# Two attention layers written out batch by batch, with two batches interleaved on every engine

## The diff under test

Both loops are written out for the eight batches, and every engine takes steps of batch b and of batch b-1 alternately, so that there are nine turns, the first and the last with one batch only. Values that the interleaving keeps alive longer get other PSUM banks. In the linear layer the mixed values and the transpose back share bank 6, and k.v and the last projection share bank 5; the projections keep banks 0 to 2. In the window layer the scores of three tiles lie side by side in banks 3 and 4, the transposed probabilities go to 5 and 6, the result to 7, and the transpose of the next normalised batch to 2. The ninth normalisation is gone from both layers, and the counts of the shared semaphores are corrected for it (`ln_base`). No arithmetic is left out or added for the eight real batches.

```diff
+UNROLLED = (L3A, L1A, )
...
-        n = b + 9 * self.ln_pos[pos]
+        n = b + self.ln_base[pos]
...
+    base, used, h_base = k.ln_base[pos], 8 * k.ln_pos[pos], 8 * (pos + 1)
+    KVQ = (1, 2, 0)
 
     def pe(eng):
-        def batch(b, half):
-            eng.wait_ge(k.ln_xT, b + 9 * k.ln_pos[pos] + 1)
-            eng.wait_ge(k.h_done, b + 8 * (pos + 1))
-            for j in range(3):
-                eng.matmul(ps[:, j, 0:L], w[:, j * D:(j + 1) * D], k.xT[:, half, 0:L], start=True, stop=True).then_inc(projected, 1)
-            for j in range(2):
-                eng.wait_ge(relued, 3 * b + 2 + j)
-                for t in range(T3):
-                    m = eng.transpose(ps[0:ROWS[t], 3 + j, t * D:(t + 1) * D], xs[:, 1 + j, t * P:t * P + ROWS[t]], k.ident[:])
-                    if j == 0 and t == 0:
-                        m.then_inc(k.xT_used, 1)
-                m.then_inc(turned, 1)
-            k.ln_transpose(eng, pos, b + 1, 1 - half)
+        def project(b, n):
+            if n == 0:
+                eng.wait_ge(k.ln_xT, b + base + 1)
+            if b:
+                eng.wait_ge(relued, 3 * (b - 1) + n + 1)
+            m = eng.matmul(ps[:, n, 0:L], w[:, KVQ[n] * D:(KVQ[n] + 1) * D], k.xT[:, b % 2, 0:L], start=True, stop=True)
+            m.then_inc(projected, 1)
+
+        def turn(b, n):
+            eng.wait_ge(relued, 3 * b + n + 1)
+            if b:
+                eng.wait_ge(copied, 2 * (b - 1) + n + 1)
+            for t in range(T3):
+                m = eng.transpose(ps[0:ROWS[t], 3 + n, t * D:(t + 1) * D], xs[:, KVQ[n], t * P:t * P + ROWS[t]], k.ident[:])
+                if n == 0 and t == 0:
+                    m.then_inc(k.xT_used, 1)
+            m.then_inc(turned, 1)
+
+        def outer(b):
             eng.wait_ge(copied, 2 * b + 2)
+            if b:
+                eng.wait_ge(last_relu, b)
             for t in range(T3):
                 m = eng.matmul(ps[:, 5, 0:D], kv[0:ROWS[t], 0, t, :], kv[0:ROWS[t], 1, t, :], start=(t == 0), stop=(t == T3 - 1))
             m.then_inc(kv_done, 1)
+
+        def mix(b):
             eng.wait_ge(masked, b + 1)
+            eng.wait_ge(relued, 3 * b + 3)
+            if b:
+                eng.wait_ge(k.h_done, h_base + b)
             eng.matmul(ps[:, 6, 0:L], mixed, xs[:, 0, 0:L], start=True, stop=True).then_inc(mixed_q, 1)
+
+        def project_out(b):
             eng.wait_ge(mixed_relu, b + 1)
+            eng.wait_ge(masked, b + 1)
+            eng.matmul(ps[:, 5, 0:L], w[:, 3 * D:4 * D], o[:, 0:L], start=True, stop=True).then_inc(last, 1)
+
+        def turn_back(b):
             eng.wait_ge(last_relu, b + 1)
+            eng.wait_ge(mixed_relu, b + 1)
             for t in range(T3):
+                m = eng.transpose(ps[0:ROWS[t], 6, t * D:(t + 1) * D], proj[:, t * P:t * P + ROWS[t]], k.ident[:])
             m.then_inc(back, 1)
         k.weights_ready(eng, key)
+        eng.wait_ge(k.h_done, h_base)
         k.ln_transpose(eng, pos, 0, 0)
+        for b in range(B + 1):
+            if b < B:
+                project(b, 0)
+            if b:
+                mix(b - 1)
+            if b < B:
+                project(b, 1)
+            if b:
+                project_out(b - 1)
+            if b < B:
+                project(b, 2)
+                turn(b, 0)
+            if b + 1 < B:
+                k.ln_transpose(eng, pos, b + 1, 1 - b % 2)
+            if b:
+                turn_back(b - 1)
+            if b < B:
+                turn(b, 1)
+                outer(b)
     def act(eng):
...
+        for b in range(B + 1):
+            if b < B:
+                rectify(b, 0)
+            if b:
+                rectify_mixed(b - 1)
+            if b < B:
+                rectify(b, 1)
+            if b:
+                rectify_out(b - 1)
+            if b < B:
+                rectify(b, 2)
+            if b + 1 < B:
+                k.ln_copy(eng, pos, b + 1, 1 - b % 2, b + used)
     def dve(eng):
...
+        for b in range(B + 1):
+            if b + 1 < B:
+                k.ln_stats(eng, pos, b + 1, 1 - b % 2)
+                k.ln_apply(eng, pos, b + 1, 1 - b % 2)
+            if b < B:
+                copy_turned(b, 0)
+            if b:
+                add(b - 1)
+            if b < B:
+                copy_turned(b, 1)
+                mask(b)
     def pool(eng):
...
+        for b in range(1, B):
+            k.ln_power(eng, pos, b, b % 2)
...
@@ window_attention @@
+    base, used, h_base = k.ln_base[pos], 8 * k.ln_pos[pos], 8 * (pos + 1)
+
+    scores = ps[:, 3:5, :].rearrange("p b c -> p (b c)")[:, 0:T3 * 2 * P].rearrange("p (t c) -> p t c", t=T3)
+    PLACES = [(0, 5, 1, 0), (1, 5, 2, 0), (0, 6, 0, 1), (1, 6, 1, 1), (2, 6, 2, 1)]
     def pe(eng):
+        def project(b):
+            eng.wait_ge(k.ln_xT, b + base + 1)
+            if b:
+                eng.wait_ge(copied, 2 * b)
             for j in range(2):
+                eng.matmul(ps[:, j, 0:LP], w[:, j * D:(j + 1) * D], k.xT[:, b % 2, :], start=True, stop=True).then_inc(projected, 1)
+
+        def score(b):
             eng.wait_ge(copied, 2 * b + 2)
+            if b:
+                eng.wait_ge(exped, 3 * b)
             for t in range(T3):
+                m = eng.matmul(scores[:, t, :], qT[:, t * P:(t + 1) * P], kT[:, t * P:(t + 2) * P], start=True, stop=False)
                 if t == 0:
                     m.then_inc(k.xT_used, 1)
+                m = eng.matmul(scores[:, t, P:2 * P], ident, mask, start=False, stop=True)
             m.then_inc(scored, 1)
+
+        def transpose_next(b):
+            if b >= 2:
+                eng.wait_ge(vcopied, b - 1)
+            k.ln_transpose(eng, pos, b, b % 2, bank=2)
+
+        def values(b):
+            eng.wait_ge(k.ln_xT, base + min(b + 2, B))
+            if b:
+                eng.wait_ge(vcopied, b)
             for t in range(T3):
                 m = eng.matmul(ps[:, 2, t * D:(t + 1) * D], kT[:, (t + 1) * P:(t + 2) * P], w[:, 2 * D:3 * D], start=True, stop=True)
             m.then_inc(vproj, 1)
+
+        def turn(b):
+            if b:
+                eng.wait_ge(turned_copied, 2 * b)
+            for n, (at, bank, t, side) in enumerate(PLACES):
                 eng.wait_ge(exped, 3 * b + 1 + t)
+                m = eng.transpose(ps[:, bank, at * P:(at + 1) * P], probs[:, t, side * P:(side + 1) * P], k.ident[:])
                 if n in (1, 4):
                     m.then_inc(turned, 1)
+
+        def mix(b):
             eng.wait_ge(turned_copied, 2 * b + 2)
             eng.wait_ge(vcopied, b + 1)
+            eng.wait_ge(k.h_done, b + h_base)
             for t in range(T3):
                 r = ROWS[t]
                 if t > 0:
+                    eng.matmul(ps[0:r, 7, t * D:(t + 1) * D], pT[:, t - 1, 0:r], vo[:, t - 1, :], start=True, stop=False)
+                m = eng.matmul(ps[0:r, 7, t * D:(t + 1) * D], pT[:, 2 + t, 0:r], vo[:, t, :], start=(t == 0), stop=True)
             m.then_inc(mixed, 1)
         k.weights_ready(eng, key)
+        eng.wait_ge(k.h_done, h_base)
+        transpose_next(0)
         eng.wait_ge(set_up, 3)
+        for b in range(B + 1):
+            if b < B:
+                project(b)
+            if b:
+                turn(b - 1)
+            if b < B:
+                score(b)
+            if b + 1 < B:
+                transpose_next(b + 1)
+            if b:
+                mix(b - 1)
+            if b < B:
+                values(b)
     def act(eng):
+        def copy_q(b):
             eng.wait_ge(projected, 2 * b + 1)
+            if b:
+                eng.wait_ge(scored, b)
             eng.copy(qT, ps[:, 0, 0:LP]).then_inc(copied, 1)
+
+        def copy_turned(b):
+            eng.wait_ge(turned, 2 * b + 2)
+            if b:
+                eng.wait_ge(mixed, b)
+            eng.copy(pT[:, 2:5, :], ps[:, 6, 0:LP].rearrange("p (t q) -> p t q", t=T3)).then_inc(turned_copied, 1)
+
+        def exponent(b):
+            eng.wait_ge(maxed, 2 * b + 2)
+            if b:
+                eng.wait_ge(turned, 2 * b)
+                eng.wait_ge(inverted, b)
             for t in range(T3):
+                eng.activation(probs[:, t, :], scores[:, t, :], ACT.Exp, bias=bias[:, t:t + 1], scale=scale,
                                accum_out=sums[:, t:t + 1]).then_inc(exped, 1)
+
+        eng.wait_ge(k.h_done, h_base)
+        k.ln_copy(eng, pos, 0, 0, used, bank=2)
+        for b in range(B + 1):
+            if b < B:
+                copy_q(b)
+            if b:
+                copy_turned(b - 1)
+            if b + 1 < B:
+                k.ln_copy(eng, pos, b + 1, 1 - b % 2, b + used, bank=2)
+            if b < B:
+                exponent(b)
     def dve(eng):
+        def copy_k(b):
             eng.wait_ge(projected, 2 * b + 2)
+            if b:
+                eng.wait_ge(vproj, b)
             eng.tensor_copy(kT[:, P:], ps[:, 1, 0:LP]).then_inc(copied, 1)
+
+        def copy_turned(b):
             eng.wait_ge(exped, 3 * b + 3)
```

(159 more changed lines are left out.)

36 lines of the change are left out of this document (1 added, 35 removed).

## What the kernel has to compute

```python
h = _L0_tok_ref(x, ...)
h = h + _L0_attn_ref(_layernorm(h), ...);  h = h + _L0_ffn_ref(_layernorm(h), ...)
h = h + _L1_attn_ref(_layernorm(h), ...);  h = h + _L1_ffn_ref(_layernorm(h), ...)
h = h + _L2_attn_ref(_layernorm(h), ...);  h = h + _L2_ffn_ref(_layernorm(h), ...)
h = h + _L3_attn_ref(_layernorm(h), ...);  h = h + _L3_ffn_ref(_layernorm(h), ...)

# second attention (windows of 128 tokens, each looks at itself and the one before)
q, k, v = split(x @ w_qkv.T)              # v is not used: the keys serve as values
k2 = v2 = concat(previous window of k, this window of k)
attn = softmax(where(mask, -big, q @ k2.T * scale))
out = (attn @ v2) @ w_out.T + b_out

# fourth attention (linear, 8 heads of 16)
q, k, v = (relu(batchnorm(x @ w.T + b)) for each of q, k, v)
attn = (q @ k.T) * 0.125                  # no softmax, so k.T @ v can be formed first
out = relu(attn @ v)
return relu(batchnorm(out @ p_w.T + p_b))
```

## Baseline

| | before |
|---|---|
| time, median of 3 runs | 2972.97 us (2968.45 to 2974.53) |
| the profiled execution: its time, its span | 2977.57 us, 2975.8 us |
| TensorE busy | 2300.8 us (77%) |
| VectorE busy | 1371.9 us (46%) |
| ScalarE busy | 891.3 us (30%) |
| GpSimd busy | 656.3 us (22%) |
| mean granted TensorE clock | 0.823 of full |
| chain that ended last | PE 53%, issue 20%, DVE 9%, POOL 7%, ACT 3%, DMA 2% |
| projections of the first batch, window attention | begin at 1475.75 us |
| last mixing matmuls, window attention | begin at 1565.5 us |
| projections of the first batch, linear attention | begin at 2617.52 us |
| last additions to `h`, linear attention | begin at 2735.9 us |

### Profiler output for the unedited kernel

The page is one execution under the profiler, slowest core; times in us unless marked ns, Lnnn a source line. Parts: engine busy times, 40 slices in busy tenths (PEclk is TensorE's granted clock), DMA queues, the critical chain, the costliest instruction groups (busy, mean ns, idle before and its releaser), DMA issues.

```text
span 2975.8 us, 68014 instructions
## 1 busy us (share of the span) xinstructions
PE 2300.8 (77%) x24518; PEld 1712.5 (58%) x24518; DVE 1371.9 (46%) x4144; ACT 891.3 (30%) x2192; POOL 656.3 (22%) x649
## 2 busy tenths in 40 slices
PE   4888888888888865999373891889987599465796
PEld 2777777777777764666253671444443466332685
DVE  4556555565565546556454353332324233323434
ACT  3343343334433321222120330233131144121252
POOL 1211221121112214211313333000000502300534
PEclk6999999899999985555585895999998599765698
DMA  8000000000000003121300222000000112100132
GB/s 239 2 3 3 3 3 3 3 3 4 3 3 3 3 2 110 54 58 54 113 28 17 80 71 75 1 0 0 0 0 0 49 50 58 39 0 0 45 99 71
DMA packets 115706, 100.41 MB, mean 34 GB/s; under 512 B 15113, under 2 KB 106401, under 8 KB 114145
## 3 DMA queue, kind: packets, MB, share of 16 engines
q1 hardware_dynamic: 99010, 71.64, 7.9%
q0 software_dynamic: 16384, 24.47, 3.0%
HBM read 54.74 MB, written 41.20 MB: 32 GB/s over the span
## 4 chain that ended last, share of the span: by engine, by line
PE 53%; issue 20%; DVE 9%; POOL 7%; ACT 3%; DMA 2%; POOLq 1%; DVEq 0%; ACTq 0%; SPq 0%
PE psum L841 8%; PE psum L857 6%; PE psum L1554 5%; PE psum L1534 4%; PE psum L1885 4%; PE psum L849 4%; PE psum L837 3%; PE psum L1788 3%; POOL routed_x L1177 2%; PE psum L836 2%; PE psum L1563 2%; POOL scratch L1187 2%; PE psum L819 1%; POOL scratch L2268 1%; PE psum L798 1%
## 5 line engine op out<-in xcount | busy, mean ns | idle before, releaser
L1788 PE MATMUL psum<-w_l 64*64 64x64 f32 (+1 forms) x13824 | 498.5, 226 | 73.2 <-DVE w_l L2222 29.0
L1788 PEld LDWEIGHTS psum<-w_l 64*64 64x64 f32 x13824 | 461.4, 138 | 121.7 <-issue 104.2
L1187 POOL DMA_INDIRECT scratch<-routed_y,scratch x192 | 197.9, 1031 | 533.6 <-DMA routed_y<-scratch 350.0
L841 PE MATMUL psum<-w_l,scratch 128*128 x620 | 252.1, 521 | 0.8 <-ACT scratch L900 0.8
L857 PE MATMUL psum<-w_l,scratch 128*128 (+3 forms) x1540 | 248.8, 295 | 0.0
L1177 POOL DMA_INDIRECT routed_x<-scratch x192 | 199.8, 1041 | 157.7 <-DVE scratch L1018 100.4
L857 PEld LDWEIGHTS psum<-w_l,scratch 128*128 128x128 f32 (+1 forms) x1540 | 224.8, 213 | 0.6 <-ACT scratch L920 0.4
L1042 DVE TENSOR_TENSOR scratch<-scratch,psum 128x256 f32<-128x256 f32 (+1 forms) x148 | 78.8, 533 | 239.9 <-ACT scratch L907 239.5
L2055 ACT COPY w_l<-psum 128x512 f32<-128x512 f32 (+1 forms) x240 | 130.1, 542 | 182.8 <-PE psum L1788 182.5
L849 PEld LDWEIGHTS psum<-ident,scratch 128*128 128x128 f32 (+1 forms) x770 | 101.7, 143 | 120.0 <-issue 104.7
L1885 PE MATMUL psum<-scratch 128*128 128x128 f32 x768 | 124.2, 338 | 57.7 <-issue 24.3
(11 more groups left out here) (319 smaller groups left out, 4172.8 us busy)
## 6 DMA issues: line engine op xcount, KB each, us to landing
scratch<-routed_x SPq DMA_DIRECT2D x60, 256.0 KB, 3.2
routed_y<-scratch SPq DMA_DIRECT2D x60, 256.0 KB, 2.4
routed_x<-zeros SPq DMA_DIRECT2D x1, 4992.0 KB, 20.4
routed_y<-zeros SPq DMA_DIRECT2D x1, 4992.0 KB, 37.7
w_l<-in_l1f_w SPq DMA_DIRECT2D x2, 2048.0 KB, 14.0
w_l<-in_l2f_w SPq DMA_DIRECT2D x1, 4096.0 KB, 17.8
routed_x<-scratch POOLq DMA_INDIRECT x192, 2.3
scratch<-routed_y,scratch POOLq DMA_INDIRECT x192, 2.6
```

Of the source, the lines that this page charges most:

```text
L841: m = eng.matmul(ps[:, hid_bank(i, p), 0:F], x, w[:, p * F:(p + 1) * F], start=True, stop=True)
L1187: eng.indirect_dma_start(got[0:r, slot, c, :], None, k.y_dram, bass.IndirectOffsetOnAxis(at[0:r, gr, t % GT, c:c + 1], 0)).then_inc(k.gath ...
L1788: m = eng.matmul(out(p)[h], lhsT(p)[h], rhs(p)[h], start=start, stop=stop)
```

## Expected

Both layers were taken as bound by handovers that leave TensorE idle. Linear 118 to 75 us (gain 43) and window 91 to 70 us (gain 21) made 64 us, so 2909 us, range 2885 to 2936 us (8 times in 10).

## Timing with the edit

The kernel now needs 2.8% less time.

The changed kernel takes 2889.3 us in the median of 4 runs (2886.68 to 2892.71), against 2972.03 us for the kernel before (2968.45 to 2974.53, 4 runs). The ratio is 0.9723, with a 95% interval of 0.9706 to 0.974: 82.7 us less. The profiled execution took 2887.46 us, its span (first to last instruction) is 2885.8 us.

The account below looks back on a forecast made before the run.

Parts of the forecast that it names:

- the kind of bound: Both layers: each batch is a chain of handovers with TensorE idle between links; the other batch's matmuls fill the pauses.
- the longest pause: Linear layer: the prediction named TensorE's pauses as waits for h, the mask and the ReLUs, without a size for each.
- the stall that stays: Each turn on TensorE: 1.0 us for copies before the outer product in the linear layer, 0.5 us in the window layer.
- TensorE's own work: Per batch at full clock: 10.6 x 0.63 = 6.7 us in the linear layer, 7.5 x 0.87 = 6.5 us in the window layer.
- the clock: TensorE's granted clock, expected near 0.9 in both layers; if the linear layer kept 0.63, 2935 us in all.
- fill and drain: First and last turns of each layer: 8 us a layer on top of eight turns.
- the ninth normalisation: Both layers: removing it gives next to nothing, as it lay in the pauses.
- The way to a slower time: Both layers: fetching written-out instructions stalls each of 18 turns by about 4.5 us, giving 2990 us; slower had chance 0.03.

## Looking back

### Why the prediction was right, and where its sizes were off

**The main cause.** The two layers became 94.8 us shorter in the traces (118.7 to 58.2 us and 91.1 to 56.8 us) because two batches are interleaved on every engine: TensorE works on one batch while VectorE and ScalarE finish the step that the other waits for, and, being dense, its work is granted the full clock. With all of the change but the interleaving, the two stretches took 88.2 and 86.7 us, and the whole kernel 0.9905 of the time before, where the changed kernel has 0.9678 to 0.9723. So about 60 us of the 95 (174.9 - 115.0) need the interleaving, and 35 come without it, by traces of one execution each. The medians of whole kernels give the same picture: of 95.7 us, 31.5 came with everything but the interleaving (2979.95 to 2948.48 us), and 64.2 with it (to 2884.27 us, measured in the same session with the ninth normalisation put back, which changed nothing that could be measured).

**The same gain split by clock.** With idle matmuls in TensorE's pauses and no other change, the linear stretch fell from 118.7 to 89.8 us, as its granted clock rose from 0.63 to 0.98: 29 us by the clock alone, after what the idle matmuls cost themselves. The changed kernel without interleaving, with idle matmuls too, took 77.7 us, another 12 us less. This code has no wait for `h`, projects the keys first, is written out, skips the ninth normalisation and has 12 idle matmuls a batch in place of 15; how the 12 us divide among these is not shown. The interleaving at equal clock took it from there to 58.2 us: 19.5 us. In the window layer everything but the interleaving brought 4.4 us (91.1 to 86.7 us), idle matmuls in that code 8.4 us (to 78.3 us, the clock from 0.83 to 0.96), and the interleaving at equal clock 21.5 us (to 56.8 us). The shares hang on the order in which the parts are taken; in the changed kernel it is the interleaving and not idle work that holds the clock up. The Trainium skill describes such behaviour on the page "TensorE: Matmul & The Clock Gate", in the section "A second HAM failure mode: psum-queue depth-cycling", for a bf16 kernel that cycles through PSUM banks (HAM is the page's name for the unit that sets the clock): short idle times between groups of matmuls, coming often enough, make the clock swing between its two levels. The traces of this float32 kernel agree: no pause of the old linear layer was longer than 1.5 us, and its clock still went between 1.2 and 2.4 GHz in every batch.

**Right: the kind of bound.** The prediction said that the old layers were chains of handovers with TensorE waiting in between, and that the other batch's matmuls would fill the waits. The waits in front of the mixing product (0.4 us), the output projection (0.6 us), the transposes back (0.8 us) and the next projections (0.9 us) of the linear layer are gone from its steady turns, each of them.

**Missed: the longest pause.** It named the waits for `h`, for the mask and for the ReLUs. The trace of the kernel before has a longer one in the linear layer, for the normalised values of the next batch (total, times, longest, in us):

```profile
PE psum L232 <- DVE xn L222: 11.9, 8, 1.5
PE psum L1257 <- ACT scratch L1269: 6.0, 8, 0.8
PE psum L1238 <- DVE h L1303: 5.9, 7, 0.9
PE psum L1254 <- ACT scratch L1278: 4.6, 8, 0.6
PE psum L1252 <- DVE scratch L1299: 3.1, 8, 0.4
```

It is 11.9 of the 34 us that TensorE was idle there, and in the window layer the same wait is 14.6 of 27 us. The sum did not suffer, since it took all pauses but one small stall as filled, and they were: in the changed kernel TensorE no longer waits for these values in either layer.

**Right: the stall that stays.** It said 1.0 us a turn of the linear layer for the copies before the outer product; 0.98 us was measured, and nothing else holds TensorE in a steady turn of that layer. In the window layer it said 0.5 us; a turn is 39.6 / 6 = 6.6 us with 35.73 / 6 = 5.95 us busy, so 0.65 us.

**Too small a gain: TensorE's own work.** The prediction took the work of a linear batch at full clock as busy time times mean clock, 10.6 x 0.63 = 6.7 us. The measured work at full clock is 39.22 / 7 = 5.6 us. The mean clock of a stretch counts the idle time too, and there the two did not fall together: the full clock was granted while TensorE had transposes and its longest wait, and the big products ran at half clock. In one batch, the 4.6 us at 0.85 to 0.90 held only 2.6 us of work, and the 10.1 us at 0.50 held 8.0. Weighted by these clocks the batch has 6.3 us of work, an estimate. An uninterleaved batch at full clock was busy for 6.04 us, and the interleaved turn for 5.6 us: there the records of the two batches' matmuls overlap at their edges, which may be the rest but is not shown to be. The window layer's work was taken as 6.5 us and is 5.95 us.

**Too small a gain: the clock.** Expected near 0.9, it is 1.00 in the steady turns of both layers (0.97 and 0.95 over the whole stretches). With the work this makes a turn of 6.58 us in the linear layer where 8.4 was forecast, and 6.6 us in the window layer where 7.8 was: eight turns each, 14.6 + 9.6 = 24 us. The direction, that density brings the clock, was called an inference; the run with idle matmuls in the old linear layer shows it. Its ground was misread, and there it was lucky: the prediction took the window layer, at 0.87, for the denser one and gave the linear layer, at 0.63, more pauses. By the share of busy time it is not so, 46.01 / 67 = 69% against 73.95 / 104 = 71%; the linear layer's batch only had the longer idle time, 4.3 against 3.5 us. Only the work counted at full clock is denser in the window layer, 5.95 of 11.0 us a batch against 5.6 of 14.9 us.

**Too small a gain: fill and drain.** The 8 us a layer allowed for the first and last turns were 58.2 - 8 x 6.58 = 5.6 us and 56.8 - 8 x 6.6 = 4.0 us: 6 us more.

Together the two stretches were forecast at 145 us and take 115 us: a gain of 95 us in place of 64. All three errors made the gain too small, 30 us together. The measured time, 2889.3 us, still lies within the range of 2885 to 2936 us, near its lower end: the medians of the whole kernel differ by 82.7 us in that session (by 95.5 us in the later one), less than the 94.8 us of the two stretches in the traces.

**Right: the ninth normalisation.** It was said to give next to nothing. Put back into the changed kernel it gave a ratio of 0.9677 to before, against 0.9678 without it, in another session.

**The way to a slower time** was that written-out code would stall each turn by about 4.5 us to be fetched; no row stood behind the 4.5 us. It did not: a steady turn of 6.58 us has 0.98 us of idle TensorE in all, for a copy, and the old order written out took 0.9957 of the time of the loops.

### What to carry to other kernels

When an engine waits between the steps of one item, let every engine take the steps of two items alternately, with banks of their own for what lives longer, and count on the pauses and on the clock both. To size it, take the durations of the same matmuls where they ran at full clock, not busy time times the mean clock of a stretch. A cheap test ahead of such a rewrite is to put idle matmuls into TensorE's pauses: what the stretch gains by that is the clock's share, and at least that much, as the idle matmuls take time themselves (here 28.9 of 118.7 us).

### What the runs showed of the hardware that was not expected

A loop in which TensorE was busy for 71% of the time, with no pause over 1.5 us, ran at a mean clock of 0.63: low for the dense projections, full for the sparse part, and, in seven of eight batches, low again for the next products. The changed kernel without interleaving, whose pauses differ in the linear layer by little more than one wait of 0.9 us a batch, had 0.81 there, with some batches of 9.5 us at full clock between others of up to 13.4 us. And 15 idle matmuls a batch took the old loop to 0.98 and made it 28.9 us shorter. Adding work to the bounding engine made the kernel 0.9918 of its time.
